# Last part of an attention and mixture-of-experts block: pair sums, additions and one normalisation moved between engines

### What is the reference?

```python
x = L0_attn_x                                    # (16, 256, 128), f32
x = x + _layernorm(_L0_attn_ref(_layernorm(x), ...))
# the change is in the last step of this line: y is the sum of two experts' rows per token
x = x + _layernorm(_L0_ffn_ref(_layernorm(x), gate_w, wg, wu, wd))

def _layernorm(x, axis=-1, eps=1e-05):
    m = jnp.mean(x, axis=axis, keepdims=True)
    v = jnp.var(x, axis=axis, keepdims=True)
    return (x - m) / jnp.sqrt(v + eps)

def body(acc, ws):                               # 8 experts, each token uses its best 2
    wge, wue, wde, we = ws
    hidden = jax.nn.silu(x_flat @ wge.T) * (x_flat @ wue.T)
    return (acc + we[:, None] * (hidden @ wde.T), None)
```

### What was edited?

VectorE sums the pairs of tile 0 itself, into `o` in SBUF; TensorE sums tiles 1 to 7. ScalarE normalises tiles 0 to 6 (tile 0 from `o`), VectorE tile 7, with four operations that read PSUM. VectorE makes all eight additions to `xt`: those of tiles 0 and 1 after the second root, 2 and 3 after the third, 4 and 5 after the fourth, then 6 and 7. GpSimd does nothing in this part.

```diff
+        first_total = o[:]
+        def total(t):
+            return ps_total[t] if t else first_total
 # gpsimd
-            for t in range(NT):
-                pool.wait_ge(S.f_on, t + 1)
-                at = xt[:, t * TT:(t + 1) * TT, :]
-                nc.gpsimd.tensor_tensor(at, at, normed[t % 2], ALU.add).then_inc(S.f_out, 1)
 # scalar
-            for t in range(NT):
+            for t in range(NT - 1):
...
-                    last = nc.scalar.activation(normed[t % 2][:, k, :], ps_total[t][:, k, :], ACT.Identity,
+                    last = nc.scalar.activation(normed[t % 2][:, k, :], total(t)[:, k, :], ACT.Identity,
 # vector
-                    dve.wait_ge(S.f_sum, q * 2 + i + 1)
+                    if q * 2 + i:
+                        dve.wait_ge(S.f_sum, q * 2 + i)
                     for k in range(TT):
-                        ins = vec_.bn_stats(stats[:, first + i * TT + k, :], ps_total[q * 2 + i][:, k, :])
+                        ins = vec_.bn_stats(stats[:, first + i * TT + k, :], total(q * 2 + i)[:, k, :])
...
+            def final_add(t):
+                dve.wait_ge(S.f_on, t + 1)
+                at = xt[:, t * TT:(t + 1) * TT, :]
+                vec_.tensor_tensor(at, at, normed[t % 2], ALU.add).then_inc(S.f_out, 1)
+
+            dve.wait_ge(S.c_on, NT)
+            dve.wait_ge(f_loaded[0], 16)
+            vec_.tensor_tensor(first_total, pair[:, 0, :, 0, :], pair[:, 0, :, 1, :], ALU.add).then_inc(S.f_first, 1)
+            dve.wait_ge(S.f_first, 1)
             final_stats(0, no_gap)
             for q in range(NT // 2):
                 final_root(q, (lambda gap, q=q: final_stats(q + 1, gap)) if q + 1 < NT // 2 else nothing)
+                if q:
+                    final_add(2 * q - 2)
+                    final_add(2 * q - 1)
+            t = NT - 1
+            _, rs, nm = final_moments[t // 2 % 2]
+            dve.wait_ge(S.f_rs, NT // 2)
+            dve.wait_ge(S.f_out, NT - 2)
+            for k in range(TT):
+                col = t % 2 * TT + k
+                last = vec_.tensor_scalar(normed[t % 2][:, k, :], ps_total[t][:, k, :], rs[:, col:col + 1], nm[:, col:col + 1],
+                                          ALU.mult, ALU.add)
+            last.then_inc(S.f_on_last, 1)
+            final_add(t - 1)
+            dve.wait_ge(S.f_on_last, 1)
+            at = xt[:, t * TT:(t + 1) * TT, :]
+            vec_.tensor_tensor(at, at, normed[t % 2], ALU.add).then_inc(S.f_out, 1)
 # tensor
-            for t in range(NT):
+            for t in range(1, NT):
                 pe.wait_ge(f_loaded[t], 16)
```

More of the change, by code:

```diff
@@ L300, in block_kernel @@
             m_xT m_xhi m_meta m_xlo m_gate_mm m_up_mm m_silu m_h m_hT m_h_out m_y_mm m_y m_dest
-            scatter_carried carried fixed f_sum f_stat f_moments f_rs f_on f_out stored""".split()
+            scatter_carried carried fixed f_first f_sum f_stat f_moments f_rs f_on f_on_last f_out stored""".split()
         S = namedtuple("Semaphores", names)(*(sem(n) for n in names))
```

### Where does the old version spend its time?

One profiled execution on the slowest core, in us unless ns is written; L12 is line 12 of the kernel. 1 busy time (PEld: TensorE's weight loads), 2 busy tenths in 40 slices (PEclk: granted clock), 3 DMA queues, 4 the chain that ended last, 5 costly groups with the idle time before them and its releaser, 6 DMA issues.

```text
span 453.4 us, 8869 instructions
## 1 busy us (share of the span) xinstructions
PE 342.7 (76%) x1981; PEld 279.8 (62%) x1982; DVE 295.3 (65%) x1252; ACT 246.3 (54%) x669; POOL 209.3 (46%) x261
## 2 busy tenths in 40 slices
PE   0748257777657684899999819999999999992940
PEld 0327254645537482788888718888888888882410
DVE  5799999999999988957876603444444444430591
ACT  2643437474656745757776505666666666651063
POOL 0140110376868773864867763444444444443044
PEclk9988786888895957999999969999999999997875
DMA  8221020201221211213212321111111111103933
GB/s 248 89 73 66 2 70 0 69 26 34 90 83 44 84 43 29 55 44 88 73 53 72 91 63 47 46 46 46 46 46 46 47 47 47 46 24 102 287 90 96
DMA packets 29951, 30.60 MB, mean 67 GB/s; under 512 B 4336, under 2 KB 24688, under 8 KB 29920
## 3 DMA queue, kind: packets, MB, share of 16 engines
q1 hardware_dynamic: 25600, 21.33, 16.6%
q0 software_dynamic: 4320, 8.92, 5.9%
HBM read 18.23 MB, written 12.01 MB: 67 GB/s over the span
## 4 chain that ended last, share of the span: by engine, by line
PE 54%; DVE 22%; ACT 9%; issue 8%; DMA 3%; POOL 1%; SPq 0%; POOLq 0%; DVEq 0%; ACTq 0%
PE ps L1300 21%; PE ps L1317 13%; PE ps L1307 6%; PE ps L1382 3%; ACT h_n L520 3%; DVE rot L788 3%; DVE g L805 2%; PE ps L1213 2%; ACT rows L537 2%; DVE stats L748 2%; PE ps L1234 2%; PE ps L1235 2%; PE ps L1291 2%; PE ps L1221 1%; DVE rot L1146 1%
## 5 line engine op out<-in xcount | busy, mean ns | idle before, releaser
L401 POOL DMA_INDIRECT lists<-rows,slot_u x64 | 81.4, 1272 | 19.3 <-issue 18.4
L435 POOL DMA_INDIRECT results<-gate,dest x71 | 70.1, 987 | 16.9 <-POOL carrier L434 11.4
L1317 PE MATMUL ps<-w_down,h_T 128*128 x568 | 75.2, 275 | 0.9 <-ACT gate L606 0.9
L1317 PEld LDWEIGHTS ps<-w_down,h_T 128*128 128x128 f32 x568 | 69.0, 192 | 1.3 <-issue 1.3
L1146 DVE TENSOR_TENSOR rot<-ps,u 128x512 f32<-128x512 f32 x71 | 49.0, 690 | 29.5 <-ACT u L595 26.6
L1300 PE MATMUL ps<-w_hi,pb_hi 128*128 x142 | 63.1, 445 | 3.5 <-DVE rot L1146 3.4
L1138 DVE COPY dest_weight<-x_c 128x1 int32<-128x1 int32 x71 | 10.9, 153 | 81.2 <-ACT pb_hi L590 81.1
L600 ACT ACTIVATE h_T<-ps 128x512 f32<-128x512 f32 x71 | 42.6, 599 | 34.8 <-PE ps L1307 34.6
L1300 PE MATMUL ps<-w_hi,pb_rows 128*128 x142 | 57.2, 403 | 0.0
L1300 PE MATMUL ps<-w_lo,pb_hi 128*128 x142 | 57.1, 402 | 0.0
L388 POOL TENSOR_TENSOR w_lo<-raw,w_hi 128x1024 fp32r<-128x1024 f32 x8 | 23.4, 2919 | 68.9 <-ACT w_hi L553 68.9
(11 more groups left out here) (171 smaller groups left out, 701.9 us busy)
## 6 DMA issues: line engine op xcount, KB each, us to landing
x_c<-lists SPq DMA_DIRECT2D x71, 65.0 KB, 1.8
raw<-experts SPq DMA_DIRECT2D x8, 512.0 KB, 3.8
w_hi<-results SPq DMA_DIRECT2D x8, 512.0 KB, 7.4
w_down<-experts SPq DMA_DIRECT2D x8, 256.0 KB, 3.9
out<-xt SPq DMA_DIRECT2D x8, 256.0 KB, 2.3
results<-gate,dest POOLq DMA_INDIRECT x71, 2.3
lists<-rows,slot_u POOLq DMA_INDIRECT x64, 2.6
lists<-raw SPq DMA_DIRECT2D x8, 65.0 KB
```

What stands on the lines that cost most here:

```text
L401: nc.gpsimd.indirect_dma_start(lists, bass.IndirectOffsetOnAxis(ap=slot_u[:, t.mod, j:j + 1], axis=0), rows[:, t.mod, j // TOPK, j % TOPK, ...
L435: nc.gpsimd.indirect_dma_start(results, bass.IndirectOffsetOnAxis(ap=dest[:, t.mod % 4:t.mod % 4 + 1].bitcast(U32), axis=0), y_out[:, t.mo ...
L1317: last = pe.matmul(ps_y, h_T[:, t.mod % 2, c * P:(c + 1) * P], w_down_cols[:, bass.ds(col + c * D, D)], start=(c == 0), stop=(c == IC - 1))
```

### How fast was the old version?

| what | value |
|---|---|
| median of 3 runs | 456.33 us (455.01 to 457.09) |
| the profiled execution, its own time | 455.29 us |
| its span in the profile | 453.4 us |
| last scatter lands, loads of the pairs issued | 414.98, 415.11 us |
| TensorE's sums, first start, busy | 419.15 us, 16.33 us in 32 records |
| ScalarE, one tile (4 activations of 128x128) | 1.50 to 1.52 us |
| granted clock of TensorE, 419 to 423 us, 424 us on | 0.50, 1.00 |
| last store issued | 448.0 us |
| issue of a store to its landing | 2.3 us (at most 3.0) |

### What happened to the run time?

The kernel now needs 1.4% less time.

The changed kernel takes 450.07 us (median of 4 runs, 449.04 to 451.31) against 455.87 us (4 runs, 455.01 to 457.09) on the same chips: 5.8 us less, ratio 0.9858, 95% interval 0.9833 to 0.9883. The prediction was 453.4 us with a range of 451.9 to 455.1: right in direction and half of the size; the result lies outside the range.

A forecast was written before the change was run, and what follows sets the result against it. Bound first by TensorE's sums, from 432 us by VectorE's chain of roots. Laid out step by step, the last store starts 3.0 us sooner, closer stores may return 0.2 us; expected 2.9 us less, 453.4 us, range 451.9 to 455.1.

The forecast's parts named there:

- the end of the span: Behind GpSimd's last addition, at 447.97 us before: the last store starts 3.0 us sooner.
- stores closer together: At the end of the last part: the last four stores are closer together, which may give back 0.2 us.
- Stalls of VectorE: Last part: small VectorE operations stand still while GpSimd adds; 4.25 us of such waiting in 12 operations goes away.
- All of it on the path: Last part: the whole 4.25 us of VectorE's waiting beside GpSimd's additions was taken to lie on the path.
- TensorE's share: TensorE's sums: one of eight (1.7 us) goes, tile 1 lands about 1.3 us after tile 0, later sums 0.6 us earlier.
- VectorE's added work: Last part: eight additions of 0.67 us, a 0.69 us pair sum, a normalisation of about 0.95 us; 7.0 us in all.
- The way to the other side: Last part: TensorE's clock rises later, ScalarE waits for buffers, 7.0 us eats the gains; 456.8 us, no chance of its own.

### Why was the prediction right in its direction and half of the size?

**The main cause.** GpSimd left the last part, and that paid twice. With the eight additions moved to VectorE and nothing else changed, the kernel took 451.68 us, and the last part, from the first load of a pair to the end, 33.74 us in place of 38.29: 4.55 of the 5.83 us that the whole change saves there (2.71 of the 4.55 behind the last addition, 1.84 before its end). The first payment is VectorE's waiting beside GpSimd's additions, the second the drain with which GpSimd's program closes.

**The step that failed: the end of the span.** The prediction moved the last store 3.0 us forward, carried the time from there to the end over unchanged and even took 0.2 us off the gain for stores closer together. From the end of the last addition to the end of the span it had been 5.43 us, although a store lands 2.3 to 3.0 us after its issue. The rest was GpSimd's closing drain: it ended 5.3 us behind GpSimd's last addition, when the last store had landed 2.9 us earlier. Without late work on GpSimd the stretch fell to 3.07 us, 2.36 us that the sum lacked. When GpSimd in the changed kernel was made only to wait for the last addition, computing nothing, the stretch was 5.62 us again and the kernel took 453.39 us (ratio to the kernel before 0.9929, in place of 0.9858). The 0.2 us for closer stores was about right: the last one took 0.3 to 0.4 us longer to land than in the trace before. Of the 2.9 us by which the forecast fell short, 2.6 lie here (the 2.36, and the 0.2 taken off, which the 3.07 us already hold); the last addition ended 3.47 us sooner, counted from the first load, where 3.07 were forecast.

**Stalls of VectorE, foreseen, and right in kind.** The prediction said that small VectorE operations stand still while GpSimd adds, 4.25 us in all. (6.1 us less 12 times 0.152 is 4.3.) After the change the three kinds of operation that had been slow fell from 0.43 to 0.60 us each to 0.14 to 0.15. With four additions for nobody put back on GpSimd, the changed kernel's last addition ended 3.53 us later, and four operations took 1.09 to 1.18 us. The Trainium skill, in "SBUF — State Buffer", section "Who interferes with whom", says that a VectorE instruction with two inputs in SBUF contends with a GpSimd instruction that reads SBUF, and calls the ports that the two share an exclusive lock. The traces agree: operations with two such inputs took up to 1.25 us, the statistics beside them, which read PSUM, 0.28 to 0.29. "All of it on the path" went too far. The last stall, 1.05 us in the fourth root, ended at 443.37 us, and ScalarE was at the tile before until 443.41, so by itself it held up nothing.

**TensorE's share, right in kind, too small.** The later sums were forecast 0.6 us earlier. The statistics of tile 5 started 16.09 us after the first load in place of 16.98, so 0.9 us. One tile less saves 1.71 us at the full clock. Against this stands that TensorE started 5.55 us after the first load in place of 4.04, 1.51 us later. The prediction took 1.3 us from 350 GB/s, where 512 KB give 1.5. The delay fell into the time at 1.2 GHz, so it costs only the work of 0.75 us at 2.4 GHz, and a clock that rose 0.13 us later (8.94 against 8.81 us after the first load) costs another 0.06: 1.71 - 0.75 - 0.06 = 0.9 us, an estimate that fits. With the first sum put back on TensorE the part was 1.35 us longer, of which about 0.4 us goes with a clock that rose 0.7 us later in that execution.

**VectorE's added work, right within 0.6 us.** The forecast had the last addition end at 444.9 us; it ended at 444.33, 0.17 of that from an earlier start of the part. Two additions in a row start 0.60 us apart (0.67 taken), while the last tile's normalisation took 1.28 us until the next operation started (0.95 taken). The pair sum did lie in idle time: VectorE had waited 11.3 us before it. The last tile's normalisation on VectorE brings nothing: with it on ScalarE, as before, the part took 33.74 us, against 33.81 with it on VectorE and the sums all on TensorE in both.

**The way to the other side did not come.** It needed a later clock and a VectorE held up by ScalarE's buffers. ScalarE did wait for buffers (1.06, 1.38 and 0.26 us before three tiles), but VectorE never waited for ScalarE in the last part, and the clock rose only 0.1 us later.

### What carries over to other kernels?

Read the end of a span engine by engine: which drain ends last, how long before that the last store has landed, and which engine's last instruction started that drain. An engine whose program closes slowly should do its last work early, even if another engine must take over; here the end of the span shrank by 2.4 us through this alone. And count the cost of work on GpSimd in VectorE's two-input operations beside it, here about one stall of up to the length of the GpSimd operation for each addition that had such operations beside it, before calling it parallel work.

### What did the runs show that was not expected?

- GpSimd's closing drain takes 5.2 to 5.3 us after its last instruction, whether that is a scatter (412.56 + 0.99 to 418.8 us), an addition (447.97 to 453.3) or a mere wait (5.22 us), while SyncE's, by its record, takes 7 ns. The Trainium skill, in "VectorE: DVE Perf Modes", section "The DRAIN you can't avoid", tells of constant drains of about 12 ns on all five engines, from ahead of and behind a kernel; SyncE's is of that size, GpSimd's is not, and here the measurement decides. What GpSimd does in those 5.2 us was not tried.
- The granted clock of TensorE rose 8.8 to 9.7 us after the first pair load in all six traces. In the three kernels in which TensorE sums all eight tiles its sums began 4.0 to 4.1 us after that load, and the clock rose at 8.8 (before), 9.4 (additions alone on VectorE) and 9.7 us (the change with the first sum put back). In the three in which it leaves the first tile out they began 5.5 to 5.6 us after it, and the clock rose at 8.9 (the change), 9.4 (GpSimd made to wait) and 8.9 us (four spare additions). So the start 1.5 us later cost no later rise. Before the sums the engine had been idle for 7.3 and 8.8 us. Why the rise varies by 0.9 us between traces was not tried. It shows in the traces compared here: where all eight tiles are summed, tile 5 is ready 0.28 and 0.45 us later than before with a rise 0.57 and 0.84 us later, half of it each time. The times of the rise are worked out from one-microsecond stretches of mixed clock; that of the kernel after:

```profile
422.00:423.00 1.00, 1.00 (x2) 0.34 (x1) 0.00 (x0) 0.00 (x0) 0.00 (x0) 0.50 1.10 347
423.00:424.00 1.00, 1.00 (x3) 0.38 (x2) 0.00 (x0) 0.00 (x0) 0.00 (x0) 0.56 1.09 345
424.00:425.00 1.00, 1.00 (x4) 0.52 (x3) 0.84 (x4) 0.00 (x0) 0.00 (x0) 1.00 1.10 350
```

The columns are the stretch, its length in us, the busy time of PE, its weight loads, VectorE, ScalarE and GpSimd, then the granted clock as a share of 2.4 GHz, the DMA share and GB/s. The clock is 0.50 until 423 us, 0.56 in the next stretch (12% of it at the full clock, so the rise is at 423.9) and 1.00 from 424 on.
